# The mixing stage on sums and sums of squares, over five pipeline steps

### What does this kernel compute?

```python
def head_stats(x):
    mean = x.mean(-1)
    var = ((x - mean[..., None]) ** 2).mean(-1)
    am = jnp.abs(x).mean(-1)
    l2 = jnp.sqrt((x * x).sum(-1))
    return jnp.stack([mean, var, am, l2], -1).mean(2)
...
stats = jnp.concatenate([head_stats(t) for t in (local_short, local_long, delta_out, v_direct)], -1)
gate_in = jnp.concatenate([hidden_states, stats], -1)
logits = (jax.nn.gelu(gate_in @ Wg1 + bg1, approximate=False) @ Wg2 + bg2) / jax.nn.softplus(logit_temp)
p = jax.nn.softmax(logits, -1)
p = jnp.clip(p, PROB_FLOOR, None)
p = p / p.sum(-1, keepdims=True)
pw = p[:, :, None, :]
o = pw[..., 0:1] * local_short + pw[..., 1:2] * local_long + pw[..., 2:3] * delta_out + pw[..., 3:4] * v_direct
res_gate = jax.nn.sigmoid(hidden_states @ Wres + bres)
static = jax.nn.sigmoid(conv_res_logit)
o = o + (static[None, None, :] * res_gate)[..., None] * local_short
og_stats = jnp.concatenate([head_stats(o), head_stats(v_direct)], -1)
og_in = jnp.concatenate([hidden_states, og_stats], -1)
og = jax.nn.sigmoid(jax.nn.gelu(og_in @ Wog1 + bog1, approximate=False) @ Wog2 + bog2)
o = o * og[:, :, :, None]
o = rmsnorm(o, norm_w)
return o.reshape(B, L, -1) @ Wo
```

### What does the change do?

The heads' statistics are made from sums and sums of squares. ScalarE squares the four paths (squares) and the mixed output (square_mixed); VectorE adds up the values (sums, mixed_sums) and the squares (square_sums, mixed_sums) of each head and makes the variance from both in features and features2. The GpSimd pieces for the moments are gone. The pipeline goes over five steps in place of four, with new lists on every engine; the mixed output o and the gate features fo have four buffers in place of two, the weights pr two in place of one. The loads come in another order, and those of xT one step later. The diff, cut to its core:

```diff
@@ buffers @@
-        bn, bo = sb("bn", [P, 4 * TPS * H, 6]), sb("bo", [P, TPS * H, 6])
-        w1, w2 = sb("w1", [P, 6, 4 * TPS * H]), sb("w2", [P, 6, TPS * H])
+        sqx, sqo = sb("sqx", [P, 4, TPS * D]), sb("sqo", [P, TPS * D])
...
@@ GpSimd @@
-            def moments(ch, st, w, total, n, ready):
...
-            pipeline(pool, B, [(0, moments_in), (2, scale_heads), (1, moments_out)], 4)
+            pipeline(pool, B, [(4, scale_heads)], 4)
@@ VectorE @@
-            def stats(k):
-
-                def f(n, b):
...
-                    for j in range(TPS):
-                        for h in range(H):
-                            ins = v.bn_stats(bn[:, (k * TPS + j) * H + h, :], path(b, k, j)[:, h, :])
...
+            def sums(n, b):
+                here(dve, X_in, n, b, 64)
+                past(dve, Z["fe_ready"], n, 2)
+                for k in (SHORT, LONG):
+                    v.tensor_reduce(s1[:, b % 2, k, :].rearrange("p (j h) -> p h j", h=H),
+                                    X[:, b, k, :, :].rearrange("p h (j e) -> p h j e", j=TPS), AX.X, ALU.add).then_inc(Z["sx_ready"], 1)
+                for k in (DELTA, VAL):
+                    v.tensor_reduce(s1[:, b % 2, k, :], groups(X[:, b, k, :, :].rearrange("p j c -> p (j c)")), AX.X,
+                                    ALU.add).then_inc(Z["sx_ready"], 1)
+
+            def square_sums(n, b):
+                for k in (SHORT, LONG):
+                    dve.wait_ge(Z["sq_ready"], 4 * n + k + 1)
+                    v.tensor_reduce(s2[:, b % 2, k, :].rearrange("p (j h) -> p h j", h=H),
+                                    sqx[:, k, :].rearrange("p (h j e) -> p h j e", h=H, j=TPS), AX.X, ALU.add).then_inc(Z["s_ready"], 1)
+                for k in (DELTA, VAL):
+                    dve.wait_ge(Z["sq_ready"], 4 * n + k + 1)
+                    v.tensor_reduce(s2[:, b % 2, k, :], groups(sqx[:, k, :]), AX.X, ALU.add).then_inc(Z["s_ready"], 1)
...
+                ch.link(v.scalar_tensor_tensor(m2[:, :, :], s1[:, b2, :, :], -1.0 / DV, s1[:, b2, :, :], ALU.mult, ALU.mult))
+                ch.link(v.tensor_tensor(m2[:, :, :], m2[:, :, :], s2[:, b2, :, :], ALU.add))
...
-                past(dve, Z["oss_ready"], n, 1)
-                for j in range(TPS):
-                    for h in range(H):
-                        ins = v.bn_stats(bo[:, j * H + h, :], o[:, b % 2, j, DV * h:DV * (h + 1)])
-                ins.then_inc(Z["bo_done"], 1)
+
+            def mixed_sums(n, b):
+                past(dve, Z["fo_ready"], n, 2)
+                past(dve, Z["f_ready"], n, 2)
+                v.tensor_reduce(s1o[:, b % 2, :], groups(o[:, b, :, :].rearrange("p j c -> p (j c)")), AX.X,
+                                ALU.add).then_inc(Z["os1_ready"], 1)
+                dve.wait_ge(Z["osq_ready"], n + 1)
+                v.tensor_reduce(s2o[:, b % 2, :], groups(sqo[:, :]), AX.X, ALU.add).then_inc(Z["os_ready"], 1)
...
-            pipeline(dve, B, [(0, stats(0)), (2, features2), (0, stats(1)), (1, logits), (0, stats(2)), (0, stats(3)),
-                              (1, weights), (2, gate), (1, combine), (0, features), (1, combine_rest), (3, finish)], 4)
+            pipeline(dve, B, [(1, features), (3, features2), (2, weights), (2, combine), (0, sums), (1, logits), (0, square_sums),
+                              (2, mixed_sums), (3, gate), (4, finish)], 4)
@@ ScalarE @@
+            def squares(n, b):
+                here(act, X_in, n, b, 64)
+                past(act, Z["s_ready"], n, 1, 4)
+                for k in range(4):
+                    s.activation(sqx[:, k, :], X[:, b, k, :, :].rearrange("p j c -> p (j c)"), ACT.Square).then_inc(Z["sq_ready"], 1)
+
...
+            def square_mixed(n, b):
+                act.wait_ge(Z["mixed"], n + 1)
+                past(act, Z["os_ready"], n, 1)
+                s.activation(sqo[:, :], o[:, b, :, :].rearrange("p j c -> p (j c)"), ACT.Square).then_inc(Z["osq_ready"], 1)
...
-            pipeline(act, B, [(3, take_of), (2, take_fo), (0, absolute(0)), (2, gelu2), (1, exp_logits), (2, exp_gate),
-                              (0, absolute(1)), (0, norms), (0, take_fe), (0, gelu), (1, absolute2), (1, norms2)], 4)
+            pipeline(act, B, [(1, norms), (3, norms2), (0, squares), (0, absolute(0)), (1, take_fe), (3, take_fo), (1, gelu), (3, gelu2),
+                              (0, absolute(1)), (4, take_of), (2, square_mixed), (1, exp_logits), (3, exp_gate), (0, absolute(2)), (0, absolute(3)),
+                              (2, absolute2)], 4)
@@ TensorE @@
-            pipeline(pe, B, [(2, hidden2), (2, gate), (3, output), (0, hidden), (0, hidden_stats), (0, logit), (2, turn_of)], 4)
+            pipeline(pe, B, [(1, hidden), (3, hidden2), (1, turn_fe), (3, turn_fo), (4, turn_of), (1, hidden_stats), (3, hidden2_stats),
+                             (4, output), (1, logit), (3, gate)], 4)
```

More of the change, by code:

```diff
@@ L394, in _ @@
             link(v.tensor_scalar(nbog2[:, :], bog2[:, :], -1.0, None, ALU.mult))
-            for k, x in enumerate((1.0 / (2 * H), 1.0 / (DV * H), 1.0 / (DV * H), 1.0 / H)):
+            for k, x in enumerate((1.0 / (DV * H), 1.0 / (DV * H), 1.0 / (DV * H), 1.0 / H)):
                 link(v.memset(fscale[:, k:k + 1], x))
@@ L1563, in mix @@
         res = sb("res", [P, 2, TPS, D])
[L1564 to L1569, removed]
+        names = ("sq_ready sx_ready s_ready l2_ready abs_ready fe_ready fe_turned fe_taken hid_ready gelu_done "
+                 "logits_ready lg_ready exp_done c0_ready mixed osq_ready os1_ready os_ready ol2_ready oabs_ready fo_ready fo_turned "
+                 "fo_taken hid2_ready gelu2_done og_ready ez_ready f_ready rs_ready of_done of_turned of_taken "
+                 "proj_ready res_ready f_done fence fence_sp fence_pool").split()
         Z = {m: sem("m_" + m) for m in names}
@@ L1572, in mix @@
         acc_in, out_out = ([sem(f"m_{m}{i}") for i in range(2)] for m in ("acc_in", "out_out"))
-        chains = {m: Chain(sem(f"m_{m}_chain")) for m in ("a", "b", "c", "d", "e", "f", "g", "h")}
+        chains = {m: Chain(sem(f"m_{m}_chain")) for m in ("features", "logits", "weights", "combine", "features2", "gate")}
         es.callback(zero_semaphores, nc, sems)
@@ L1598, in store @@
                 sp.dma_start(out_d[n], res[:, b % 2, :, :]).then_inc(out_out[b % 2], 16)
-            pipeline(sp, B, [(0, load), (4, load_acc), (5, store)], 4)
+            unrolled(B, [(0, load), (1, load_x), (4, load_acc), (6, store)], 4)
             all_over(sp, out_out, B)
@@ L1605, in here, with groups @@
             eng.wait_ge(sems[b], (n - b) * (per // 4) + per)
+        def groups(x):
+            return x.rearrange("p (g e) -> p g e", e=DV)
         @block.gpsimd
@@ L1619, in scale_heads @@
                     ins = g.tensor_tensor(of[:, j, :].rearrange("p (h e) -> p h e", h=H),
-                                          o[:, b % 2, j, :].rearrange("p (h e) -> p h e", h=H), bc(f2[:, j, :], DV, 2), ALU.mult)
+                                          o[:, b, j, :].rearrange("p (h e) -> p h e", h=H), bc(f2[:, j, :], DV, 2), ALU.mult)
                 ins.then_inc(Z["of_done"], 1)
-            def moments(ch, st, w, total, n, ready):
[L1625 to L1647, removed]
-            pipeline(pool, B, [(0, moments_in), (2, scale_heads), (1, moments_out)], 4)
+            pipeline(pool, B, [(4, scale_heads)], 4)
         @block.vector
@@ L1670, in features @@
                 dve.wait_ge(Z["abs_ready"], 16 * n + 16)
-                past(dve, Z["fo_turned"], n, 2)
-                b %= 2
-                ch = chains["b"]
-                ch.begin(dve, n)
[L1675 to L1678, removed]
+                dve.wait_ge(Z["sx_ready"], 4 * n + 4)
+                dve.wait_ge(Z["s_ready"], 4 * n + 4)
+                past(dve, Z["fo_turned"], n, 4)
+                b2 = b % 2
+                ch = chains["features"]
+                ch.begin(dve, n)
+                ch.link(v.scalar_tensor_tensor(m2[:, :, :], s1[:, b2, :, :], -1.0 / DV, s1[:, b2, :, :], ALU.mult, ALU.mult))
+                ch.link(v.tensor_tensor(m2[:, :, :], m2[:, :, :], s2[:, b2, :, :], ALU.add))
+                for k, of_k in ((0, s1[:, b2, :, :]), (1, m2[:, :, :]), (3, l2[:, :, :])):
+                    ch.link(v.tensor_reduce(fe[:, b2, :, k::4].rearrange("p j t -> p t j"),
+                                            of_k.rearrange("p t (j h) -> p t j h", h=H), AX.X, ALU.add))
+                f4 = fe[:, b2, :, :].rearrange("p j (t k) -> p (j t) k", t=4)
                 mark(dve, v.tensor_tensor(f4, f4, bc(c["fscale"][:, :], 4 * TPS, 1), ALU.mult), Z["fe_ready"], n)
-                ch.link(v.tensor_copy(fo[:, b, :, 4:8], fe[:, b, :, 12:16]))
+                ch.link(v.tensor_copy(fo[:, b, :, 4:8], fe[:, b2, :, 12:16]))
                 ch.end()
@@ L1684, in logits @@
                 dve.wait_ge(Z["logits_ready"], n + 1)
-                ch = chains["c"]
+                past(dve, Z["exp_done"], n, 1)
```

(180 more changed lines are left out.)

60 lines of the change are left out of this document (26 added, 34 removed).

### Where does the old version spend its time?

How to read it: one execution, slowest core, us unless ns; L and a number is a source line. 1 busy time by engine, 2 the same in 40 slices (tenths; PEclk the granted TensorE clock), 3 DMA queues, 4 the chain that set the end, 5 groups by cost and what they waited for, 6 DMA issues and landing times. The chain is left out here.

```text
span 3993.7 us, 78638 instructions
## 1 busy us (share of the span) xinstructions
PE 3404.4 (85%) x23650; PEld 2385.5 (60%) x23650; DVE 2989.5 (75%) x8415; ACT 1949.5 (49%) x4364; POOL 1538.9 (39%) x1969
## 2 busy tenths in 40 slices
PE   1799999999999788888857895999997788888887
PEld 0466666666666344444427895888886455555554
DVE  3688888888888466666648991878444888888885
ACT  1444444444444466666633342212222676777774
POOL 0345444454444555555520002323331334434433
PEclk9999999999999999999988997989998677777777
DMA  9211111111111255555559996566675334434431
GB/s 211 63 56 56 57 58 58 56 56 55 58 58 54 72 160 143 155 153 148 157 134 260 320 284 186 148 164 177 159 171 167 122 124 142 143 120 146 143 122 43
DMA packets 743686, 515.01 MB, mean 129 GB/s; under 512 B 364168, under 2 KB 695072, under 8 KB 740384
## 3 DMA queue, kind: packets, MB, share of 16 engines
q1 hardware_dynamic: 729104, 481.19, 43.5%
q0 software_dynamic: 9600, 29.37, 2.1%
q10 hardware_dynamic: 4752, 1.50, 0.2%
HBM read 307.29 MB, written 221.38 MB: 132 GB/s over the span
## 5 line engine op out<-in xcount | busy, mean ns | idle before, releaser
L617 PE MATMUL banks<-wgu,f_xT 128*128 128x352 f32 x2048 | 641.9, 467 | 27.3 <-ACT f_xT L561 23.6
L617 PEld LDWEIGHTS banks<-wgu,f_xT 128*128 128x128 f32 x2048 | 380.0, 190 | 251.5 <-issue 59.0
L921 PE MATMUL banks<-p_xT,wqkv 128*128 128x512 f32 x768 | 386.3, 633 | 40.9 <-DVE p_y L778 27.0
L635 PE MATMUL banks<-wd,f_hT 128*128 128x256 f32 (+1 forms) x1536 | 377.5, 387 | 2.6 <-ACT f_hT L585 2.6
L1144 PE MATMUL banks<-l_win,l_band 128*64 128x64 f32 x4096 | 301.2, 335 | 76.9 <-DMA l_band<-bands_d 55.6
L1144 PEld LDWEIGHTS banks<-l_win,l_band 128*64 128x64 f32 x4096 | 299.4, 168 | 78.5 <-issue 78.5
L635 PEld LDWEIGHTS banks<-wd,f_hT 128*128 128x128 f32 (+1 forms) x1536 | 280.7, 189 | 98.7 <-issue 42.5
L776 DVE SCALAR_TENSOR_TENSOR p_y<-banks,taps,p_y 128x511 f32<-128x511 f32 x320 | 237.2, 741 | 133.3 <-ACT p_y L845 127.7
L590 ACT COPY f_dn<-banks 128x256 f32<-128x256 f32 x128 | 47.8, 373 | 516.7 <-PE banks L635 516.7
L1663 DVE BATCH_NORM_STATS2 m_bn<-m_X 128x6 f32<-128x64 f32 x2048 | 268.7, 224 | 22.2 <-DMA m_X<-loc_d 16.3
L921 PEld LDWEIGHTS banks<-p_xT,wqkv 128*128 128x128 f32 x768 | 138.7, 199 | 203.4 <-issue 140.3
(11 more groups left out here) (232 smaller groups left out, 7886.4 us busy)
## 6 DMA issues: line engine op xcount, KB each, us to landing
loc_d<-l_loc SPq DMA_DIRECT2D x16, 2048.0 KB, 13.4
s_qk<-qkT_d SPq DMA_DIRECT2D x64, 512.0 KB, 6.3
m_X<-loc_d SPq DMA_DIRECT2D x64, 512.0 KB, 6.6
bands_d<-taps_d SPq DMA_DIRECT2D x4, 4096.0 KB, 39.5
f_x<-in_hidden_states SPq DMA_DIRECT2D x128, 128.0 KB, 2.1
xnT_d<-f_xT SPq DMA_DIRECT2D x128, 128.0 KB, 1.9
f_keep<-in_hidden_states SPq DMA_DIRECT2D x128, 128.0 KB, 2.0
acc_d<-f_dn POOLq DMA_DIRECT2D x128, 128.0 KB, 2.1
```

What stands on the lines that cost most here:

```text
L617: ins = t.matmul(psum[2 + 2 * m + half][:, 0:GH], xT[:, b, 2 + k, :], c["wgu"][:, k, at:at + GH], start=k == 0, stop=k == 1)
L635: ins = t.matmul(psum[1][:, 0:D], hT[0:w, b, k, :], c["wd"][0:w, k, :], start=k == 0, stop=k == 5)
L921: ins = t.matmul(banks[:, p % 2, :], c["wqkv"][:, k, i // 2, (i % 2) * P:(i % 2 + 1) * P], xT[:, b, k, :], start=k == 0, stop=k == 1)
```

### What were the times without the change?

| | before |
|---|---|
| time, median of 3 runs | 4004.36 us (3986.06 to 4017.0) |
| profiled execution: time, span | 3995.26 us, 3993.7 us |
| busy over the span: PE, DVE, ACT, POOL | 85%, 75%, 49%, 39% |
| busy from 3500 to 3600 us (mixing): PE, DVE, ACT, POOL | 84.78, 87.50, 72.86, 39.04 us |
| granted TensorE clock from 3500 to 3600 us | 0.72 of full speed |
| the sum with the output (VectorE, L1768, two a step) begins in the chain of waits at | 3499.66, 3526.55, 3582.04 us |
| VectorE before L1700 waits for ScalarE's exponential (L1787), 3150 to 3994 us | 53.0 us in 30 steps |

### What was predicted before the run?

VectorE, 88% busy in the mixing stage, was expected to wait on the other engines' chain: 32 steps add 160 us and the fifth pipeline step 15 to 20, giving 4180 us, range 4070 to 4260.

### Faster or slower?

Change in run time: +4.6%.

The kernel after takes 4186.77 us (median; 4185.11 to 4190.69), the kernel before 4006.2 us (3986.06 to 4017.0): the ratio is 1.0458, with a 95% interval of 1.0416 to 1.0501. It became slower by about 181 us.

What follows compares the result with a forecast made beforehand.

Steps and rivals of the forecast that it cites:

- the mechanism: Mixing stage: VectorE returns for logits after about 15 us, the other engines' serial chain takes about 20, so VectorE waits 5.
- one sum over 1024 elements on VectorE: Statistics on VectorE: 1.2 us for each sum, 12 us for ten, replacing 80 short instructions of 10.5 us a step.
- VectorE's work from features to logits: VectorE in a mixing step: output gate's features, weights, mixing and four sums, about 15 us.
- chain from features to logits: Other engines in a step: transposes, feature and gate matmuls, GELU, absolutes, copy, projection, then logits' matmuls, about 20 us.
- VectorE's wait before the logits, a step: VectorE in each mixing step stands idle 5 us until the logits' matmuls are done.
- length of a step: Mixing stage: a step grows from about 27.5 us to about 32.5 us.
- 32 steps, growth in all: Mixing stage: the longer steps, 32 of them, add 160 us.
- further cost of the fifth pipeline step, once: Pipeline of the mixing stage: going over five steps adds some 15 to 20 us.
- a term put at nothing: TensorE's clock in the chain: the prediction gave no cost for it and took four feature matmuls at 2.0 us.
- The step that said that the change does not lighten VectorE: VectorE's statistics: 10.5 us of short instructions a step give way to sums of 12 us and four small feature operations.
- The counter-case: TensorE and ScalarE run the chain in under 15 us, VectorE never waits, about 4015 us; within 1% had chance 0.12.

### Why the prediction came out near, and which of its terms were off

**The main cause.** In the new order VectorE makes a sequence's features and comes back for its logits in the same step, while TensorE runs the whole output projection of another sequence, which waits for ScalarE's copy, before the logits' matmuls. VectorE waited 160.8 us for them in 28 of 30 steps. With the projection moved behind the logits, and nothing else changed, the kernel took 4016.32 us in place of 4186.77, beside 3999.71 us for the kernel before on that chip, and the wait was gone.

**What was forecast.** 4180 us, measured 4186.77; the mechanism (in each step a chain of about 20 us on the other engines, from the features to the logits, against about 15 us of VectorE's own work) was the one that the runs showed. The terms:

| term, us | forecast | measured in the trace |
|---|---|---|
| one sum over 1024 elements on VectorE | 1.2 | 1.17 |
| VectorE's work from features to logits | 15 | 15.6 |
| chain from features to logits | 20 | 22.2 in the step at 3602 us |
| VectorE's wait before the logits, a step | 5 | 5.4 on average (160.8 / 30), 5.9 in the middle of the stage (106.6 / 18) |
| length of a step | 32.5 | 33.7 in the middle of the stage (27.15 before; 3300 to 3900 us, between the first and the last sum with the output) |
| 32 steps, growth in all | 160 | 169.5 between the first and the last sum with the output, 31 steps |
| further cost of the fifth pipeline step, once | 15 to 20 | the first sum with the output comes 17.2 us later after the first load (120.8 in place of 103.6) |

**Where it missed.** The chain was sized too short, 20 us where the step that begins at 3602 us in the profile took 22.2, because its durations were taken from one step of the kernel before. There TensorE ran the feature matmuls (L1885) at full clock: 1.98 us for four. In the kernel after the same four took 3.78 us, and the output gate's two 1.91 in place of 1.3; the low clock behind that was a term put at nothing, and the last section shows it. The projection took 6.77 us in place of 5.4, but that is in part the choice of step: over the stage it took 5.9 us a step before (188.1 / 32) and 6.1 after (194.8 / 32). Only the logits' matmuls were shorter, 1.84 in place of 3.0. So a step in the middle of the stage grew by some 6.5 us and not 5.0, which in 32 steps would be about 208 us. That the total still came within 7 us is in part luck: the first and last steps, in which not all pieces run, grew less, so that 31 steps grew by 169.5 us, 5.5 each.

The once-only cost was forecast well for the changed kernel, but it is not a fixed price of the fifth step. With the projection behind the logits the first sum with the output comes 11.1 us later than before, and the stage is only 8 us longer in all (933.3 us against 925.1), though its steps in the middle are 0.65 us longer (27.8 against 27.15). How much of the late start the extra step makes, as apart from the new lists, no run separates.

**What the statistics themselves cost.** The step that said that the change does not lighten VectorE held: its busy time in the stage rose by 43.3 us, 1.4 us a step. With the projection moved and the wait gone the kernel is 0.5% slower than before (ratio 1.0049, 1.0032 to 1.0065), about 17 us; of this the stage shows 8, and the profiled execution had most of its excess ahead of the stage (26 of 34 us), where the change leaves the work as it was. The sums are slow enough for that: 1024 elements took 1.17 us and 512 took 0.64, so 1.04 ns an element, with some 0.1 us on top, and ten such sums (11.7 us) are no cheaper than 80 statistics instructions of 0.13 us (10.5 us). VectorE: DVE Perf Modes in the Trainium skill lists additions along a row (tensor_reduce) as having only the 1x mode, that is no faster one (section The perf-mode tier table). The traces are in keeping with it: an ordinary addition of 512 elements of two operands took the same 0.64 us.

**The counter-case.** The strongest way to the other side was that TensorE and ScalarE would run the chain in under 15 us and VectorE would not wait, with steps of 27.5 us and 4015 us in all. That is what the kernel did when the projection stood behind the logits: 4016.32 us, steps of 27.8 us, and no wait for the logits between 3300 and 3900 us.

### What carries over to other kernels?

When a software pipeline is re-cut, look, on the engine that bounds it, for pairs of pieces of the same item that now lie in one step: what the other engines must do between the two has to fit into what the bounding engine does meanwhile. Add up that chain in the order of the other engines' lists, since an in-order engine puts unrelated work (here a projection of 6.77 us that itself waited for a copy) in its way, and move such work behind. Work taken from the bounding engine ahead of such a wait is worth nothing: with the four sums of values halved, 2.1 us a step less, the kernel took 4193.05 us beside 4186.77. Behind the wait it is worth its full time: with the four sums of squares halved, again 2.1 us a step less, it took 4120.38 us.

### What did the runs show of the hardware?

While TensorE runs its part of the chain from the features to the logits, its clock is mostly low, and that lengthens VectorE's wait. Stretches of one step of the kernel after, of which 3605.8 to 3613.0 us holds the feature matmuls and 3616.3 to 3624.7 us the projection and the logits (length, busy us and count of PE, PEld, DVE, ACT and POOL, then the granted clock, DMA share and GB/s):

```profile
3602.60:3605.80 3.20, 1.97 (x9) 1.07 (x10) 2.73 (x12) 2.24 (x10) 2.58 (x6) 0.50 0.83 285
3605.80:3613.00 7.20, 7.18 (x15) 3.19 (x13) 6.68 (x20) 3.23 (x4) 0.00 (x0) 0.50 0.05 15
3613.00:3616.30 3.30, 0.00 (x0) 0.00 (x0) 3.27 (x5) 3.28 (x12) 0.00 (x0) 0.50 0.35 113
3616.30:3620.00 3.70, 3.69 (x9) 2.98 (x10) 1.84 (x2) 2.19 (x2) 0.00 (x0) 0.50 0.99 338
3620.00:3624.70 4.70, 4.70 (x26) 4.11 (x25) 0.00 (x0) 0.00 (x0) 0.00 (x0) 0.73 0.71 220
```

After idling 3.90 us for the features, TensorE is granted 0.50, that is 1.2 GHz, through the transposes and feature matmuls (7.18 us busy of 7.20), through its idle 3.3 us for the copy, and into the projection; only in the projection does the mean rise to 0.73. TensorE: Matmul & The Clock Gate in the Trainium skill says, in the section What's actually happening, that the throttled state is the default and activity releases it; the trace agrees in part, with 0.50 after the idle time and 0.73 within the projection, but with 0.50 still behind 7.18 busy us of transposes and feature matmuls.

What the clock is worth can be read from two of the 18 steps between 3300 and 3900 us of the same kernel, in which the four feature matmuls took 2.35 and 2.36 us. One of them:

```profile
3543.21 2.35 PE L1886 MATMUL banks<-m_feT,wg1s 16*128 16x512 f32 x4
...
3557.39 0.17 DVE L1676 TENSOR_TENSOR m_lg<-banks,bg 128x16 f32<-128x16 f32 x1 [3.79 <-PE banks L1897]
```

TensorE was granted 0.87 on the mean from 3543.20 to 3546.40 us. VectorE waited 3.79 and 3.80 us for the logits in these two steps; in the other sixteen, with the four at 3.77 or 3.78 us, it waited 6.2 us on average. So a wait of 3.8 us stays with the clock up at the feature matmuls. As an estimate from these rows, the low clock makes 2.4 us of wait in nine of ten of some 30 steps, about 65 of the 181 us. No run changed the clock alone.

The wait does not by itself keep the clock low. One feature matmul in ns (least, median, most) in the kernel after, with the projection behind the logits, and in the kernel before:

```profile
L1886 PE MATMUL banks<-m_feT,wg1s x128: 587/1056/1217, 3104.4 to 4109.4; 16*128 16x512 f32 x128
L1886 PE MATMUL banks<-m_feT,wg1s x128: 587/1056/1218, 3122.1 to 3964.0; 16*128 16x512 f32 x128
L1885 PE MATMUL banks<-m_feT,wg1s x124: 587/587/1217, 3114.3 to 3932.0; 16*128 16x512 f32 x124
```

With the wait gone the median stays at 1056 ns (the means are 1031 and 937), and the logits are in time all the same: the order is the main cause, and the low clock came with the new order of the lists. In three steps running with the projection behind the logits TensorE idled 3.27, 0.57 and 3.79 us ahead of the turning of the features, and the four matmuls took 3.78 us (granted 0.50 from 3577.00 to 3580.60 us), 1.98 us (granted 1.00 from 3599.70 to 3606.50 us) and 3.78 us. That is no rule: with the sums of squares halved, TensorE idled 6.40 us in one step and the four took 2.06.

With the new lists a gap shows up on VectorE before the first instruction of a step that nothing in the profile explains: 2.3 us at most, five times in 600 us with the projection behind the logits (10.9 us in all), about once in four steps, where the kernel before had 3.8 us in its five. Every engine's list is repeated in a loop of four steps, so the loop's turn is a likely place; this was not tried.
